# Packed tile numbers and paired 64-row halves in a graph network kernel

## The edit

Four tile numbers of 6 bits are packed into one word in the setup (four VectorE operations on one partition). `Tiles` loads 16 such words at once, enough for 64 steps, and takes a step's number out with a shift and a mask into a register of its own; it replaces `Numbers` for the tile numbers in all three loops. The gated stage is written in pairs of steps: the edge features of an even step lie on partitions 0 to 63 and those of an odd step on 64 to 127, the edge weights `wee` stand in both halves, and the edge matmul becomes, for a pair, four matmuls of 64 rows and 256 columns, in place of two of 128 rows and 512 columns. The rings of the gated stage go from 4 to 8.

```diff
+class Tiles:
+    def __init__(self, eng, name, packs):
+        self.regs = [eng.alloc_register(f"{name}{i}") for i in range(2 * CH)]
...
+    def of(self, s):
+        if s not in self.known:
+            count = len(self.regs)
+            g = s // PACKED
+            if g // count != self.group:
+                self.group = g // count
+                self.eng.load(self.regs, self.packs[0:1, self.group * count:(self.group + 1) * count])
+            out = self.eng.alloc_register(f"{self.name}at{s}")
+            at = s % PACKED
+            src = self.regs[g % count]
+            if at:
+                self.eng.reg_alu(out, src, BITS * at, ALU.logical_shift_right)
+                src = out
+            if at < PACKED - 1:
+                self.eng.reg_alu(out, src, (1 << BITS) - 1, ALU.bitwise_and)
+            self.known[s] = self.eng.snap(out, min_val=0, max_val=NT - 1)
+        return self.known[s]
...
 def gated_steps(nc, a, k, sb, ps, sem):
-    RING = 4
+    RING = 8
...
-                        nc.tensor.matmul(edge_ps[:, i.slot(2)], eat[:, i.slot(RING)], k["wee"][:],
-                                         start=True, stop=True).then_inc(edge_made, 1)
...
+                def edge_pair(s):
+                    for side in range(2):
+                        pe.wait_ge(ea_in[(s + side) % RING], (s // RING + 1) * 16)
+                    for c in range(2):
+                        cols = slice(c * D, (c + 1) * D)
+                        for side in range(2):
+                            rows = slice(side * DE, (side + 1) * DE)
+                            last = nc.tensor.matmul(edge_ps[:, side, cols], eat[rows, s % RING // 2], k["wee"][rows, cols],
+                                                    start=True, stop=True)
+                            if c == 1:
+                                last.then_inc(edge_made, 1)
...
+                for s in range(0, STEPS + 4, 2):
+                    if s < STEPS:
+                        edge_pair(s)
+                    if 2 <= s < STEPS + 2:
+                        core(s - 2)
+                    if 4 <= s:
+                        total(s - 3)
+                    if 2 <= s < STEPS + 2:
+                        core(s - 1)
+                        total(s - 2)
+                    if s < STEPS:
+                        turn(s)
+                        turn(s + 1)
...
+                for s in range(0, STEPS + 4, 2):
+                    if s >= 4:
+                        add(s - 4)
+                    if s < STEPS:
+                        make_z(s)
+                    if 2 <= s < STEPS + 2:
+                        message(s - 2)
+                    if s < STEPS:
+                        make_z(s + 1)
+                    if s >= 4:
+                        add(s - 3)
+                    if 2 <= s < STEPS + 2:
+                        message(s - 1)
...
-                tiles = Numbers(dve, f"{n}tile", k["tile_i"], NT - 1, U)
+                tiles = Tiles(dve, f"{n}tile", k["packs"])
```

More of the change, by code:

```diff
@@ L36 @@
 CH = 8
+PACKED = 4
+BITS = 6
 BASE = -(-E // P) + -(-N // P) - 1
@@ L113, with __init__ @@
 class Numbers:
-    def __init__(self, eng, name, row, highest, first=0):
-        self.eng, self.row, self.highest, self.first = eng, row, highest, first
+    def __init__(self, eng, name, row, highest):
+        self.eng, self.row, self.highest = eng, row, highest
         self.regs = [eng.alloc_register(f"{name}{i}") for i in range(CH)]
@@ L123, in of @@
             s0 = s // CH * CH
-            self.eng.load(self.regs, self.row[0:1, self.first + s0:self.first + s0 + CH])
+            self.eng.load(self.regs, self.row[0:1, s0:s0 + CH])
             for i in range(CH):
                 self.known[s0 + i] = self.eng.snap(self.regs[i], min_val=0, max_val=self.highest)
+        return self.known[s]
+class Tiles:
+    def __init__(self, eng, name, packs):
+        self.eng, self.name, self.packs = eng, name, packs
+        self.regs = [eng.alloc_register(f"{name}{i}") for i in range(2 * CH)]
+        self.known = {}
+        self.group = -1
+    def of(self, s):
[14 more added lines that the diff above has]
+            self.known[s] = self.eng.snap(out, min_val=0, max_val=NT - 1)
         return self.known[s]
@@ L173, in gnn @@
         k["row_i"] = sb("row_i", [1, ST], I32)
-        k["tile_i"] = sb("tile_i", [1, U + ST], I32)
+        k["tile_i"] = sb("tile_i", [1, ST], I32)
+        k["packs"] = sb("packs", [1, ST // PACKED], I32)
         k["wee"] = sb("wee", [P, 2 * D])
@@ L328, in setup @@
         esplit = sem("esplit", scope)
-        zeroed = sem("zeroed", scope)
         dve_own = sem("dve_own", scope)
@@ L334, in setup @@
         emean_made = sem("emean_made", scope)
-        padded = sem("padded", scope)
         eb_made = sem("eb_made", scope)
@@ L380, in _ @@
                 act.dma_start(k["acc"][:, :, 0:D], a["x"].rearrange("(t p) f -> p t f", p=P)).then_inc(loaded, 16)
-                act.wait_ge(padded, 1)
                 act.dma_start(k["wee"][0:DE, 0:D], a["W1"][D:D + DE, :]).then_inc(loaded, 16)
                 act.dma_start(k["wee"][0:DE, D:], a["Wg"][D:D + DE, :]).then_inc(loaded, 16)
+                act.dma_start(k["wee"][DE:, 0:D], a["W1"][D:D + DE, :]).then_inc(loaded, 16)
+                act.dma_start(k["wee"][DE:, D:], a["Wg"][D:D + DE, :]).then_inc(loaded, 16)
                 act.dma_start(k["w2"][:], a["W2"].rearrange("(c p) f -> p c f", p=P)).then_inc(loaded, 16)
@@ L391, in _ @@
                 act.dma_start(k["row_i"][:], k["d_row"].rearrange("s one -> one s")).then_inc(row_in, 16)
-                act.wait_ge(zeroed, 1)
-                act.dma_start(k["tile_i"][0:1, U:], k["d_tile"].rearrange("s one -> one s")).then_inc(row_in, 16)
+                act.dma_start(k["tile_i"][:], k["d_tile"].rearrange("s one -> one s")).then_inc(row_in, 16)
                 act.wait_ge(win_f, 1)
@@ L403, in _ @@
                 act.wait_ge(table_out, 16 * (1 + SW * PARTS))
-                act.wait_ge(loaded, 16 * 8)
+                act.wait_ge(loaded, 16 * 10)
             @block.gpsimd
@@ L425, in _ @@
                     nc.gpsimd.indirect_dma_start(out=ewin[:, j], out_offset=None, in_=a["ea4"], in_offset=at).then_inc(win_in, 16)
-                pool.wait_ge(loaded, 16 * 8)
+                pool.wait_ge(loaded, 16 * 10)
                 for t in range(NT):
@@ L460, in _ @@
                 link = Chain(dve, dve_own)
-                nc.vector.memset(k["tile_i"][:], 0).then_inc(zeroed, 1)
-                nc.vector.memset(k["wee"][:], 0.0).then_inc(padded, 1)
                 for c in w:
@@ L475, in _ @@
                     link(last)
-                dve.wait_ge(loaded, 16 * 8)
+                dve.wait_ge(loaded, 16 * 10)
                 nc.vector.tensor_reduce(easum[:], ea[:].rearrange("p c k -> p k c"), AX.X, ALU.add).then_inc(counted, 1)
@@ L552, in _ @@
                     nc.vector.tensor_copy(gd[:, 0:1], ge[:, 0:1]).then_inc(esplit, 1)
+                dve.wait_ge(row_in, 32)
+                four = k["tile_i"][:].rearrange("one (g t) -> one g t", t=PACKED)
+                link(nc.vector.tensor_copy(k["packs"][:], four[:, :, PACKED - 1]))
+                for t in reversed(range(PACKED - 1)):
+                    link(nc.vector.scalar_tensor_tensor(k["packs"][:], k["packs"][:], float(1 << BITS), four[:, :, t],
+                                                        ALU.mult, ALU.add))
                 dve.wait_ge(eb_made, 1)
@@ L559, in gated_steps @@
 def gated_steps(nc, a, k, sb, ps, sem):
-    RING = 4
+    RING = 8
     with ExitStack() as scope:
         xw = sb("g_xw", [P, RING, 2 * D], F32, scope)
-        eat = sb("g_eat", [P, RING, P], F32, scope)
+        eat = sb("g_eat", [P, RING // 2, P], F32, scope)
         z = sb("g_z", [P, 2, 2 * D], F32, scope)
@@ L568, in gated_steps @@
         msg = sb("g_msg", [P, 2, D], F32, scope)
-        hot = sb("g_hot", [P, 2, P], F32, scope)
+        hot = sb("g_hot", [P, 4, P], F32, scope)
         edge_ps = ps("edge_ps", [P, 2, 512], scope)
@@ L585, in gated_steps @@
         added = sem("g_added", scope)
-        padded = sem("g_padded", scope)
         with nc.Block() as block:
@@ L591, in _ @@
                 rows = Numbers(sp, "g_row", k["row_i"], RMAX)
-                def body(i):
-                    if i.back(RING).live:
-                        sp.wait_ge(edge_made, i.back(RING).done)
+                for s in range(STEPS):
+                    half = s % 2 * DE
+                    if s >= RING:
+                        sp.wait_ge(edge_made, s - RING + 1)
                         nc.sync.nop(nofuse=True)
-                    sp.dma_start(eat[0:DE, i.slot(RING)], a["ea64t"][:, bass.ds(rows.of(i.s), P)]).then_inc(ea_in[i.slot(RING)], 16)
@@ L598, in _ @@
-                sp.wait_ge(padded, 1)
-                every_step(body, U, STEPS, 0)
+                    sp.dma_start(eat[half:half + DE, s % RING // 2], a["ea64t"][:, bass.ds(rows.of(s), P)]
```

(66 more changed lines are left out.)

## What the kernel has to compute

```python
def _L0_gnn_ref(x, edge_index, edge_attr, W1, b1, W2, b2, Wg, bg, gamma, beta):
    src, dst = (edge_index[0], edge_index[1])
    ei = jnp.concatenate([x[src], edge_attr], axis=-1)        # 256 + 64 features
    core = jnp.maximum(ei @ W1 + b1, 0.0) @ W2 + b2
    gate = jax.nn.sigmoid(ei @ Wg + bg)
    msg = gate * core
    agg = jax.ops.segment_sum(msg, dst, num_segments=x.shape[0])
    ...
def _gatv2_conv(x, src, dst, eattr, Wl, Wr, We, att, bias, concat):
    m = xl[src] + xr[dst] + e
    score = jnp.sum(jax.nn.leaky_relu(m, NEG_SLOPE) * att, -1)
    smax = jax.ops.segment_max(score, dst, num_segments=N)
    ex = jnp.exp(score - smax[dst])
    denom = jax.ops.segment_sum(ex, dst, num_segments=N)
    alpha = ex / (denom[dst] + 1e-16)
    out = jax.ops.segment_sum(alpha[:, :, None] * xl[src], dst, num_segments=N)
```

## The kernel as it stood

| what | value |
|---|---|
| profiled execution, its time | 4019.61 us |
| its span | 4017.4 us |
| busy over the span: PE, DVE, ACT, POOL | 86%, 79%, 53%, 53% |
| 150 to 1180 us (gated steps): PE, DVE, ACT busy | 1018.15, 666.49, 329.10 of 1030 us, granted clock 0.99 |
| 1400 to 2760 us (steps of the first attention): PE, DVE, ACT busy | 1283.77, 1214.44, 1101.60 of 1360 us, granted clock 1.00 |
| 2960 to 3900 us (mostly steps of the second attention): PE, DVE, ACT busy | 838.88, 813.32, 511.30 of 940 us, granted clock 0.98 |

### Its profile

The page is one execution under the profiler, slowest core; times in us unless marked ns, Lnnn a source line. Parts: engine busy times, 40 slices in busy tenths (PEclk is TensorE's granted clock), DMA queues, the critical chain, the costliest instruction groups (busy, mean ns, idle before and its releaser), DMA issues. The chain is left out here.

```text
span 4017.4 us, 91814 instructions
## 1 busy us (share of the span) xinstructions
PE 3438.6 (86%) x25032; PEld 2874.1 (72%) x25032; DVE 3177.0 (79%) x10861; ACT 2110.4 (53%) x8696; POOL 2110.6 (53%) x1927
## 2 busy tenths in 40 slices
PE   5499999999995699999999999999177999999990
PEld 2266666666662398999999999998056888888880
DVE  4566666666667698899889888888777888888887
ACT  0133333333332387888888887887334555555550
POOL 0533333333333487777777777774465444444443
PEclk8699999999997899999999999999598999999995
DMA  5544444444431488777888787775202333333331
GB/s 191 149 119 120 121 119 121 119 120 120 119 102 58 124 171 168 160 161 159 159 161 160 158 160 156 159 159 98 78 21 63 102 100 103 105 106 105 103 95 36
DMA packets 273064, 492.89 MB, mean 123 GB/s; under 512 B 73038, under 2 KB 123050, under 8 KB 272592
## 3 DMA queue, kind: packets, MB, share of 16 engines
q0 software_dynamic: 147008, 383.36, 41.9%
q1 hardware_dynamic: 114854, 90.80, 7.6%
q10 hardware_dynamic: 10730, 13.14, 1.0%
HBM read 455.09 MB, written 32.04 MB: 121 GB/s over the span
## 5 line engine op out<-in xcount | busy, mean ns | idle before, releaser
L1192 POOL DMA_INDIRECT t_xl<-d_xl,idx x832 | 804.2, 967 | 657.5 <-PE banks L1246 506.7
L1246 PE MATMUL banks<-t_xl,t_exps_t 128*128 128x128 f32 (+1 forms) x4160 | 740.4, 309 | 143.9 <-ACT t_exps_t L1279 143.5
L1273 ACT ACTIVATE t_exps<-banks,t_low 128x128 f32<-128x128 f32 x2080 | 729.0, 361 | 0.2
L610 POOL DMA_INDIRECT g_xw<-d_xw,idx x416 | 393.2, 945 | 635.1 <-DVE g_z L671 631.1
L1216 PE MATMUL banks<-t_leaky,att_col 128*128 128x128 f32 x4992 | 717.0, 280 | 0.0
L1199 POOL DMA_INDIRECT t_xl<-d_xr,idx x416 | 643.5, 1547 | 128.7 <-issue 125.7
L1216 PEld LDWEIGHTS banks<-t_leaky,att_col 128*128 128x128 f32 x4992 | 658.0, 191 | 20.4
L1308 DVE SCALAR_TENSOR_TENSOR acc<-acc,t_fade,banks 128x128 f32 (+1 forms) x2080 | 661.9, 367 | 1.3 <-issue 0.6
L1246 PEld LDWEIGHTS banks<-t_xl,t_exps_t 128*128 128x128 f32 x4160 | 530.1, 192 | 174.3 <-ACT t_exps_t L1279 169.0
L1265 ACT ACTIVATE t_slope<-banks 128x512 f32<-128x512 f32 (+1 forms) x832 | 410.2, 493 | 407.3 <-PE banks L1236 405.8
L1230 PE MATMUL banks<-ident,t_xl 128*128 128x128 f32 x2496 | 559.9, 278 | 34.6 <-DMA t_xl<-d_xr,idx 21.6
(11 more groups left out here) (191 smaller groups left out, 5820.3 us busy)
## 6 DMA issues: line engine op xcount, KB each, us to landing
t_dlb<-d_dl SPq DMA_DIRECT2D x104, 256.0 KB, 3.3
g_eat<-in_ea64t SPq DMA_DIRECT2D x416, 32.0 KB, 2.4
t_xl<-d_xl,idx POOLq DMA_INDIRECT x832, 4.2
t_ea<-d_ea SPq DMA_DIRECT2D x208, 36.0 KB
d_xw<-s_xws SPq DMA_DIRECT2D x26, 256.0 KB, 2.2
g_xw<-d_xw,idx POOLq DMA_INDIRECT x416
d_xl<-p_xls SPq DMA_DIRECT2D x26, 256.0 KB, 2.0
d_xr<-p_xr SPq DMA_DIRECT2D x26, 256.0 KB, 2.2
```

Source lines behind the costliest of these rows:

```text
L1192: nc.gpsimd.indirect_dma_start(out=xl[:, i.slot(RING)], out_offset=None, in_=k[f"d_xl{layer}"], in_offset=at).then_inc(xl_in[i.slot(RING)] ...
L1246: last = nc.tensor.matmul(sum_ps[:, j.slot(2), cols], exps_t[:, j.slot(2), h * P:(h + 1) * P], xl[:, j.slot(RING), cols], start=True, stop ...
L1273: last = nc.scalar.activation(exps[:, j.slot(2), cols], wide_ps[:, j.slot(2), cols], ACT.Exp, bias=low[:, j.slot(2), h:h + 1], accum_out=s ...
```

## Expected

Prediction: TensorE bounds the gated steps, VectorE paces the attention steps; 4018 us less 94 us (attention, rarer tile loads net of extraction) and 73 us (gated, overlapping halves) gives 3851 us, range 3745 to 3950.

## Timing with the edit

New time over old: 0.9687, so faster.

The kernel takes 3891.64 us after the change (median of four runs, 3890.43 to 3898.56) against 4018.03 us before; the ratio is 0.9687, 95% interval 0.967 to 0.9703. That is 126 us less. The profiled execution of after took 3898.56 us, with a span of 3896.8 us, so its trace shows about 120 us of the gain.

A forecast was written before the change was run, and what follows sets the result against it.

The forecast's parts named there:

- Gated steps are bound by TensorE, and the edge matmul holds 0.86 us of a step: Gated loop: TensorE's matmuls follow without a gap, 2.49 us between edge matmuls, of which the edge matmul holds 0.86 us.
- 0.35 us saved per pair, 73 us: Gated loop: a pair's 1.72 us edge work, 0.86 if halves fully overlap, was taken to save 0.35 us over 208 pairs.
- Changing between whole and half arrays should cost something twice a pair: Gated loop, TensorE: each pair pays twice for changing array shape; no separate size given within the 0.35 us saved.
- Tile loads of the gated loop hide behind TensorE already: Gated loop: loads of tile numbers are hidden behind TensorE, so rarer loads gain nothing there.
- Loads of eight numbers cost 1.53 us; rarer loads take 127 us off their 159: Both attention loops: 52 loads each make 159 us; seven longer ones per loop, at 2.3 us, leave 32.
- The shift and mask will show by 0.04 us a step, 33 us: Attention loops, after VectorE's wait: extraction adds a guessed 0.04 us in each of 832 steps, 33 us back, net 94.
- The sum, 3851 us: Whole kernel: 4018 us less 94 us from attention and 73 us from the gated steps.
- The way to the other side (no overlap, 0.4 us for each change of array, half of the packing's gain lost): Whole kernel slower, about 4120 us: gated pairs add 166 us, register work eats half of 127 us; chance of slower 0.08.

## Review

### Why the prediction came out right, and which of its terms missed

The main cause of the measured 126 us: the gated steps, bound by TensorE, became shorter because the edge matmuls of two steps run at the same time in the two halves of the array (1.07 us a pair in place of 1.72; with both steps put in the same half it is 1.92 us and the kernel is 1.2% slower than before the change). The gated stage changed alone gave 93.5 us. The packed tile numbers gave the other 33 to 38 us; with their register work moved ahead of the waits they gave about 144 us (3786.5 us, against 3930.9 us with the gated stage changed alone).

- *Gated steps are bound by TensorE, and the edge matmul holds 0.86 us of a step.* Right. The profile shows no gap of TensorE in this loop before or after, and the loop followed the edge work.
- *0.35 us saved per pair, 73 us.* The mechanism was right and the size low. The 0.35 us was a choice between no overlap and full overlap, as no row of before showed either, and that it came near is partly luck. A pair went from 4.98 to 4.52 us, and 0.46 us x 208 = 96 us, near the 93.5 us of that part alone. The halves overlap completely: two passes start together, and the next two 0.22 us later, which saves 0.86 us.
- *Changing between whole and half arrays should cost something twice a pair.* Right, and it is all that kept the saving under 0.86 us: about 0.2 us a change, 0.40 us a pair. The edge work holds 0.21 us more than its passes need, and the rest of the pair grew from 3.26 to 3.45 us, with the weights at the start of the edge work and behind it loaded late. The Trainium skill, "TensorEngine Tiling (Array Packing)", Key Properties, says that tiles can run in parallel and that changing the tiling mode drains the engine. The trace agrees with the first (1.07 against 1.92 us for the same eight passes), and the second fits the 0.2 us at each change.
- *Tile loads of the gated loop hide behind TensorE already.* Right: with the packed words alone this loop took 1030 us, as before.
- *Loads of eight numbers cost 1.53 us; rarer loads take 127 us off their 159.* Right in size only without the shift and mask: then the two attention loops took 127 us less than with eight numbers at a time. In the changed kernel the time beyond plain steps fell from 168 to 60 us, by 108, as a load of 16 words cost about 4.3 us there and not the estimated 2.3.
- *The shift and mask will show by 0.04 us a step, 33 us.* This is the step that failed. The plain step of the first attention went from 3.17 to 3.27 us and that of the second from 1.82 to 1.89 us, 71 us in all, and the loads stretched as well. Leaving the extraction out made the changed kernel 93 us faster, nearly three times the guess. The reason is its place. On VectorE it stands behind the wait for the scores, on ScalarE behind the wait for VectorE's result; the guess looked at VectorE only, taking the attention steps to go at its pace. With the register work of ScalarE alone moved ahead of its wait, the plain step of the first attention fell to 3.21 us and that of the second stayed at 1.89; with both engines' moved they are 3.17 and 1.82 us again. So in the first attention a step paid on both engines in turn, in the second on VectorE alone. With both moved, loads included, the kernel takes 3786.5 us, 111 us less than the changed one; 57 us of that came with ScalarE alone.
- *The sum, 3851 us.* The measured 3892 us is 41 us higher, and errors of opposite sign met in it. In the profiled execution, which took 3899 us, the attention loops gave 37 us in place of 94, the gated loop gave 93 in place of 73, and the stretches outside the loops took 10 us more, which the sum did not have.
- *The way to the other side (no overlap, 0.4 us for each change of array, half of the packing's gain lost).* Its parts were real, one of them at half its size. A change cost 0.2 us; without overlap the gated pair takes 5.37 us against 4.98 before, which is 81 us and not 166. The extraction and the longer loads ate more than half of the 127 us. The overlap decided the direction of the gated stage: with both steps in one half the kernel, packed words included, is 1.2% slower than before, with one in each it is 3% faster.

### What to carry to other kernels

A matmul of 64 rows in a loop bound by TensorE was worth pairing here because the two lie in different halves of the array; in the same half the pair lost. Each change between 64-row and 128-row matmuls has its price (0.2 us here), so 64-row matmuls should stand next to each other, as in the pair; other groupings were not tried. Register arithmetic that the profile does not count as busy is priced by where it stands in the queue: put it, and the loads of registers, ahead of the wait and not behind it, and do so on each engine of the chain between steps. A step that grows with a fixed period of a few steps points to such code, since busy time shows nothing of it.

### What the runs showed of the hardware

- Passes of 64 rows and 256 columns in float32 that all lay in one half of the array started 0.22 us apart, the pace of 128-row passes in the whole array (0.86 us for two matmuls of 512 columns, 0.215 us per 256). With one in each half, two started together and the next two 0.22 us later: eight passes took 1.07 us, in one half 1.92 us.
- Each change between 64-row and 128-row matmuls cost about 0.2 us: the first weights behind it were not loaded ahead, and a pair with two changes and no overlap was 0.39 us longer than two steps of before.
- A gap of 0.83 us before an instruction stood for a load of eight registers on VectorE, 1.19 us for 16; on ScalarE a load of 16 showed as a gap of 3.24 us, of which 2.08 us passed after VectorE's result was there. In the second attention, steps with a shift, a mask or both behind the wait took 1.84 to 1.92 us, against 1.82 without.
- With loads and extraction placed ahead of the waits on both engines, plain steps took 3.17 and 1.82 us, as if there were none; what stayed of a load of 16 was a gap of 0.53 us on VectorE.
